# Linear attention: the clip of the second half of the exponentials on GpSimd

**Trace summary.** The page is one execution under the profiler, slowest core; times in us unless marked ns, Lnnn a source line. Parts: engine busy times, 40 slices in busy tenths (PEclk is TensorE's granted clock), DMA queues, the critical chain, the costliest instruction groups (busy, mean ns, idle before and its releaser), DMA issues. The chain is left out here.

```text
span 4103.4 us, 106549 instructions
## 1 busy us (share of the span) xinstructions
PE 3856.4 (94%) x33992; PEld 2993.1 (73%) x33992; DVE 3013.6 (73%) x7587; ACT 2823.1 (69%) x6420; POOL 1820.6 (44%) x1728
## 2 busy tenths in 40 slices
PE   7888899999979999898999989999999989998999
PEld 5666688888746666685666677888888867776777
DVE  7888655555569999657999955777777767775665
ACT  5666455555569999757999975777777767774333
POOL 3333222222258888536777753333333321112443
PEclk9999999999999999999999999999999989999999
DMA  0000100000010000100000010000000000000000
GB/s 18 9 9 10 48 8 6 6 6 6 7 43 9 8 8 8 27 18 10 8 8 8 13 28 29 1 0 0 0 0 0 0 3 4 3 3 6 12 12 12
DMA packets 109259, 42.48 MB, mean 10 GB/s; under 512 B 91232, under 2 KB 107872, under 8 KB 108512
## 3 DMA queue, kind: packets, MB, share of 16 engines
q1 hardware_dynamic: 109152, 41.10, 3.9%
HBM read 20.16 MB, written 4.19 MB: 6 GB/s over the span
## 5 line engine op out<-in xcount | busy, mean ns | idle before, releaser
L1142 POOL TENSOR_TENSOR l_rc<-l_rc,l_rs 128x1024 f32<-128x1024 f32 x128 | 303.6, 2372 | 201.4 <-DVE l_rs L1334 201.4
L1209 ACT ACTIVATE l_prob<-l_prob,l_mx 128x128 f32<-128x128 f32 x1024 | 312.1, 390 | 0.0
L1820 POOL TENSOR_TENSOR mb_steps<-w_upto,mb_dta 128x1024 f32<-128x1024 f32 x64 | 121.4, 1896 | 354.7 <-DVE mb_dta L2077 354.7
L711 POOL TENSOR_TENSOR ca_prob<-ca_prob,ca_sm 128x1232 f32<-128x1232 f32 x64 | 143.9, 2249 | 299.3 <-DVE ca_sm L877 299.3
L1234 PE MATMUL l_qk_ps<-w_local,l_hT 128*128 128x512 f32 x512 | 248.8, 609 | 13.1 <-DVE l_rs L1334 11.1
L1136 POOL TENSOR_TENSOR l_prob<-l_prob,l_sm 128x1024 f32<-128x1024 f32 x128 | 242.8, 1897 | 16.9 <-DVE l_sm L1320 16.9
L1119 POOL TENSOR_TENSOR l_rc<-l_rc,l_ss 128x1024 f32<-128x1024 f32 x128 | 243.4, 1902 | 12.5 <-POOL l_rc L1142 4.5
L1977 PE MATMUL mb_x_ps<-w_wx,mb_xT 128*128 128x256 f32 x1024 | 236.9, 384 | 0.0
L1329 DVE TENSOR_REDUCE l_ss<-l_sq 128x16 f32<-128x1024 f32 x128 | 156.1, 1219 | 77.3 <-ACT l_sq L1173 76.9
L2542 POOL TENSOR_TENSOR mo_hid<-mo_hid,mo_gate 128x1024 f32<-128x1024 f32 x64 | 121.7, 1901 | 201.7 <-DVE mo_hid L2688 201.7
L1977 PEld LDWEIGHTS mb_x_ps<-w_wx,mb_xT 128*128 128x128 f32 x1024 | 190.0, 191 | 23.2
(11 more groups left out here) (354 smaller groups left out, 11993.2 us busy)
## 6 DMA issues: line engine op xcount, KB each, us to landing
la_xin<-in_x SPq DMA_DIRECT2D x64, 64.0 KB
l_h<-lt_y SPq DMA_DIRECT2D x128, 32.0 KB
lt_quad<-lt_y SPq DMA_DIRECT2D x32, 128.0 KB
out_x<-k_x SPq DMA_DIRECT2D x64, 64.0 KB, 1.5
l_h<-lt_y SPq DMA_DIRECT2D x128, 31.8 KB
lt_quad<-lt_y SPq DMA_DIRECT2D x32, 127.0 KB
ca_ctxT<-in_ctx_T SPq DMA_DIRECT2D x128, 19.2 KB
wr_state<-in_p_state SPq DMA_DIRECT2D x1, 2438.5 KB, 11.9
```

Of the source, the lines that this page charges most:

```text
L1142: gp.tensor_tensor(wide(rc[l][:]), wide(rc[l][:]), wide(rs[l][:]), ALU.add).then_inc(*pool_sum.did("rot"))
L1209: ex = sc.activation(p[:, a, j], p[:, a, j], ACT.Exp, bias=mx[l][:, a, j:j + 1])
```

**Timings so far.**

| what | value |
|---|---|
| median of 3 runs | 4103.48 us (4102.7 to 4106.04) |
| span of the profiled execution | 4103.4 us |
| TensorE (PE) busy | 3856.4 us, 94% |
| VectorE (DVE) busy | 3013.6 us, 73% |
| ScalarE (ACT) busy | 2823.1 us, 69% |
| GpSimd (POOL) busy | 1820.6 us, 44% |

**Computes.**

```python
xn = x / jnp.maximum(jnp.linalg.norm(x, axis=-1, keepdims=True), 1e-12)
proj = jnp.einsum('bhtd,rhdm->rbhtm', xn, omega)             # R = 2, M = 32
arg = jnp.clip(proj * sqrt_2s - s, -20.0, 20.0)
feat = jnp.exp(arg) / np.sqrt(M).astype(np.float32)
feat = feat * jnp.sqrt(jnp.maximum(quad_weights, 0.0))[:, None, None, None, None]
```

**Change tried.** VectorE clips the first half only. GpSimd clips the second half in place, after its two normalising operations and the residual add of the same trip, under a semaphore of its own (pool_feat); TensorE waits for that one ahead of the second half's scores. GpSimd's wait for the second exponential stands ahead of the residual add. It also waits once, at the start, for the bounds.

```diff
--- before.py
+++ after.py
@@ -263,7 +263,8 @@
         vec_norm = Stage(m.sem("vec_norm"), "stats mv")
         vec_qkv = Stage(m.sem("vec_qkv"), "qkv ss ssm")
         vec_mask1 = Stage(m.sem("vec_mask1"), "m1")
-        vec_feat = Stage(m.sem("vec_feat"), "clip0 clip1")
+        vec_feat = Stage(m.sem("vec_feat"), "clip0")
+        pool_feat = Stage(m.sem("pool_feat"), "clip1")
         vec_mask = Stage(m.sem("vec_mask"), "m0")
         vec_out = Stage(m.sem("vec_out"), "den rden att")
         vec_last = Stage(m.sem("vec_last"), "x")
@@ -320,9 +321,10 @@
                 gp.wait_ge(zeroed, NZERO)
                 for i in range(4):
                     gp.memset(by_head(vpad[i])[:, :, :, HD:HD + 1], 1.0).then_inc(zeroed, 1)
-                for stage in (pool_norm, pool_key):
+                for stage in (pool_norm, pool_key, pool_feat):
                     stage.start(gp)
                 gp.wait_ge(loaded, NLOAD)
+                gp.wait_ge(prep, 8)
                 gp.wait_ge(made, NMADE)
                 gp.wait_ge(zeroed, NZERO + 4)
 
@@ -349,8 +351,17 @@
                         gp.wait_ge(*pe_norm.at("xnT", b, ago=2))
                         gp.tensor_tensor(xn[l][:], off[l][:], rstd[l][:, 1:2].to_broadcast([T, C]), ALU.mult
                                          ).then_inc(*pool_norm.did("xn"))
+                        if at(FEAT):
+                            gp.wait_ge(*act_feat.at("e1", at(FEAT)))
                         gp.tensor_tensor(flat(g.x[:, bass.ds(b.index, 1), :]), xin[l][:], bout, ALU.add
                                          ).then_inc(*pool_norm.did("xb"))
+                    elif at(FEAT):
+                        gp.wait_ge(*act_feat.at("e1", at(FEAT)))
+                    b = at(FEAT)
+                    if b:
+                        f = many(ef[b.lane][:, 2:4])
+                        gp.tensor_scalar(f, f, high[:, 0:1], low[:, 0:1], ALU.min, ALU.max
+                                         ).then_inc(*pool_feat.did("clip1"))
 
                 pipeline(gp, g.NB, LAST + 2, step, turn=4)
 
@@ -452,7 +463,7 @@
                         mm.then_inc(*pe_feat.did("f"))
                     b = at(SCORE)
                     if b:
-                        te.wait_ge(*vec_feat.at("clip1", b))
+                        te.wait_ge(*pool_feat.at("clip1", b))
                         te.wait_ge(*vec_mask.at("m0", b))
                         scores(b, 1).then_inc(*pe_score1.did("s1"))
                     b = at(OUT)
@@ -573,11 +584,10 @@
                                         ).then_inc(*vec_mask1.did("m1"))
                     b = at(FEAT)
                     if b:
-                        for u in (0, 1):
-                            v.wait_ge(*act_feat.at(f"e{u}", b))
-                            f = many(ef[b.lane][:, 2 * u:2 * u + 2])
-                            v.tensor_scalar(f, f, high[:, 0:1], low[:, 0:1], ALU.min, ALU.max
-                                            ).then_inc(*vec_feat.did(f"clip{u}"))
+                        v.wait_ge(*act_feat.at("e0", b))
+                        f = many(ef[b.lane][:, 0:2])
+                        v.tensor_scalar(f, f, high[:, 0:1], low[:, 0:1], ALU.min, ALU.max
+                                        ).then_inc(*vec_feat.did("clip0"))
                     b = at(QKV)
                     if b:
                         l = b.lane
```

**After the run.** Change in run time: -0.16%.

| kernel | median | lowest to highest | runs |
|---|---|---|---|
| before, timed beside it | 4103.52 us | 4100.48 to 4107.88 | 20 |
| changed | 4097.58 us | 4094.15 to 4101.14 | 20 |

The ratio is 0.9984, with a 95% interval of 0.9978 to 0.9991: 5.9 us faster, where 26 us were forecast. The profiled execution of the changed kernel has a span of 4098.0 us; VectorE's busy time fell from 3013.6 to 3004.8 us and GpSimd's rose from 1820.6 to 1878.4 us. A clip of 0.77 us in each of 64 batches left VectorE, some 49 us of work, and yet its busy time fell by 8.8 us only.

The account below looks back on a forecast made before the run. VectorE and TensorE were taken as nearly full in the linear attention; removing TensorE's wait was to gain 0.41 to 0.46 us for each of 64 batches, 26 to 29 us, giving 4077 us, range 4069 to 4092 us.

Parts of the forecast that it names:

- What bounds the stage, VectorE through TensorE's wait for the attention: Linear attention: TensorE's one real wait per batch, 0.46 us until VectorE has written the attention, 23.1 us over 56 batches.
- That nothing else in TensorE's order waits for VectorE that long: Linear attention, TensorE's order: no other wait for VectorE as long as the 0.46 us before the transpose.
- The price of the clip on GpSimd: Second half's clip on GpSimd: estimated at 1.1 to 1.4 us, between a fill and a product of two tensors, 1.90 us.
- The way to a slower kernel that was named: GpSimd's clip needs about 3 us, scores wait 0.95 us longer in each of 64 batches, about 4164 us; slower: chance 0.12.
- That the moved work costs VectorE nothing: VectorE's order in linear attention: the second clip's 0.77 us leaves it, with no cost to VectorE from GpSimd's clip counted.
- GpSimd's subtraction would gain: GpSimd in linear attention: its subtraction gains once VectorE's second clip no longer runs beside it; no size given.
- The size without the collision: Linear attention: 0.41 to 0.46 us gained for each of 64 batches, 26 to 29 us in all.
- Its period before: Linear attention: batches follow each other every 7.14 us, from first score matmuls at 301.56 and 308.70; about 6.7 us after.

**Why the prediction was wrong.**

The main cause: GpSimd's clip, 1.19 us long, makes an operation of VectorE on 32 columns wait until it is over. That operation, the floor under the sums of squares, took 181 ns and takes 702 ns (medians), and it stands ahead of the first mask, on the chain that sets the batch. In the batch read in the trace VectorE gained 0.64 us by the moved clip, and 0.56 us went back there (0.74 us in place of 0.18 us). The kernel took 4097.6 us where 4103.5 us were measured before. With the floor computed by a reduction that doesn't wait, and all else as in the change, it took 4079.3 us; with GpSimd's clip cut into two instructions, so that the floor waits for the first only, 4078.2 us. So 18 to 19 us of the 26 us that were forecast came with that wait gone or cut short; 3.3 us of the 18.3 us fell at the stage's end under a lower clock, which is told below.

- What bounds the stage, VectorE through TensorE's wait for the attention: right in part. From 60 to 460 us TensorE was busy for 359 us of 400 and VectorE for 331 us, and TensorE's wait for the attention (23.1 us from 60 to 460 us) did vanish, to 0.2 us. But the forecast took that wait as all that TensorE owes VectorE. The second half's scores also wait for the first mask, whose end at 308.56 lay 0.14 us before their start at 308.70 in the profile before. VectorE had to keep its lead down to that mask. With the mask late a batch takes 7.11 us on average, where it took 7.27 us.
- That nothing else in TensorE's order waits for VectorE that long: this step failed. A wait of 23.6 us for the first mask took the old wait's place. With the floor in the form of a reduction it was 1.6 us.
- The price of the clip on GpSimd, estimated at 1.1 to 1.4 us: right, 1.19 us, and the clip was ready 1.3 us before the scores that read it. The way to a slower kernel that was named, a clip too late for the scores, didn't come about.
- That the moved work costs VectorE nothing, a term that stood in the sum at zero without a reason: this is the main step that failed. It cost 0.52 us a batch (702 in place of 181 ns). The forecast mentioned that GpSimd's subtraction would gain when VectorE's second clip no longer ran beside it. It did, from 727 to 402 ns. The forecast did not ask which of VectorE's operations would lie beside GpSimd's clip. In the kernel before, with both clips left on VectorE and a clip of a spare tile added on GpSimd, the floor took 635 ns and the kernel 4129.3 us, 26 us more, though nobody read that tile.
- The size without the collision, 26 to 29 us: close. 24.0 and 25.1 us came once the floor no longer waited for the whole clip, and both times lie inside the range that was given. Its period before was read from one batch, though. Every fourth batch takes longer, so the mean was 7.27 us and not 7.14 us; with the floor as a reduction two of four take 6.65 to 6.68 us, near the 6.7 us forecast, but the mean is 6.89 us. The difference, 0.38 us, is what the forecast called 0.41 to 0.46 us. TensorE then waits for the first mask for 1.6 us only, from 60 to 460 us.

What the trace shows is a hold for the length of an instruction: in 60 of the 64 batches of the changed kernel the floor began while GpSimd's clip ran, from 0.27 to 0.58 us after it, and in each of them it ended 0.03 to 0.04 us after the clip. In the batch read, that is 308.02 and 307.98 us; beside the clip of the spare tile it is 306.67 and 306.63 us, and with two half clips the floor ended 0.03 us after the first. A reduction beside the same clip isn't touched (222 ns, 220 ns without it). The Trainium skill, page "SBUF — State Buffer", section "Who interferes with whom", says the same in its rule: a pair of SBUF ports is shared by VectorE and GpSimd, whoever issues first keeps it for the whole instruction, a tensor-scalar operation within SBUF may need it and a reduction never does on this chip. The runs agree as far as they go: the floor as a tensor-scalar operation was held to the clip's end (702 ns), the floor as a reduction was not (222 ns), and GpSimd's subtraction was held when VectorE's clips had begun first (727 ns). That it is the ports that are held no run here shows by itself.

One smaller thing is shown by one profile of each kernel and by no run alone. The last scores of the stage began at 480.56 us before the change and at 471.19 us after it, 9.4 us earlier. From there to the last reciprocal the kernel before took 6.5 us (until 487.09), the changed one 9.8 us (until 480.98), so 6.1 us were left. The granted TensorE clock was 0.53 from 470 to 480 us, close to the lower of its two levels, 1.2 GHz, where it was 1.00 before, at 2.4 GHz. First before, then after (PE, PEld, DVE, ACT and POOL busy, granted clock, DMA share and GB/s), and the last scores of both:

```profile
470.00:480.00 10.00, 8.56 (x128) 6.24 (x120) 8.39 (x16) 4.04 (x8) 0.00 (x0) 1.00 0.01 2
...
480.56 1.16 PE L432 MATMUL la_score<-la_ef 64*128 64x128 f32 x16 [0.89 <-DVE la_sm L555]
```

```profile
470.00:480.00 10.00, 7.96 (x88) 6.06 (x87) 3.27 (x6) 1.32 (x4) 0.00 (x0) 0.53 0.01 2
...
471.19 2.08 PE L443 MATMUL la_score<-la_ef 64*128 64x128 f32 x16 [1.16 <-DVE la_sm L566]
```

In those last batches the clip has no normalisation ahead of it on GpSimd and lies beside VectorE's first clip, which then takes up to 1603 ns in place of 805 ns; TensorE waited for it and for the mask, 0.74 and 1.16 us, just before the clock fell. With the floor as a reduction the first clip was held as long (1607 ns), the wait ahead of the last scores was 1.16 us too, and yet the clock stayed at 1.00 and that part took 6.5 us again (456.40 to 462.93). So 3.3 us of the 18.3 us between these two kernels came at the low clock, and why the clock fell in one of them and not in the other stays open.

**What to carry to other kernels.**

Work that moves to GpSimd can make VectorE wait for up to the length of each GpSimd instruction; so lay the new instruction's span over VectorE's row of operations, and price each tensor-scalar operation within SBUF that falls into it, the tiny ones too, by what is left of that span. If such an operation stands on the chain, give it another form, as the reduction did here, or cut GpSimd's instruction into pieces: two halves cost GpSimd 0.33 us more and made the kernel 19.3 us faster than one whole did. And read a period over a whole turn of the loop: one batch gave 7.14 us here, where the mean of four was 7.27 us. A stretched instruction in the trace before, such as GpSimd's subtraction at 727 ns where its twin takes 399 ns, tells of such a collision, and it will show in the other direction when work changes sides.

**What the runs showed of the hardware.**

- An operation of 181 ns took up to 747 ns because of the other engine, while the profile counts it as busy: neither a wait nor an idle time shows it. Only the spread of its durations does (181/702/747 ns).
- GpSimd's clip of 128x1024 in f32, with two operations and both bounds from memory, took 1193 ns, one of 128x512 took 767 ns: an estimate from the two is 0.83 ns for a column and 0.34 us besides. The Trainium skill, page "GPSIMD Engine Reference", section "Engine selection", puts operations with one input at about the line rate and those with two inputs at about twice VectorE's time. The slope here is 1.2 columns in a ns, and a product of two tensors of 128x1024 took GpSimd 1897 ns where this clip took 1193 ns; no run here has the line rate by itself to compare with.
- The hold passed to VectorE between two instructions of GpSimd that stood one behind the other, and GpSimd's pair took 1.52 us, no longer than two times 0.77 us: the floor's 0.18 us of work cost GpSimd nothing that can be seen.
